# Cross-attention on one core: three low parts of each head and a halved normalisation on GpSimd, and a last key chunk of full width

## The chip, the cores and the metric

The kernel runs on one core of a Trainium2 chip. The metric is the device time of one execution in microseconds (us), the median of several runs.

## The reference, cut to what matters

Two batches, 1024 queries, hidden size 640 in 8 heads of 80, and 2048 context rows of which the last 4 are "tokens" with a path of their own. What is computed:

```
query = hidden @ Wq; keyt = enc @ Wk; valt = enc @ Wv        # enc: 2044 rows
hs = softmax(query keyt^T / sqrt(80)) valt, per head          # (2, 1024, 640)
ca_hs2 = a small attention over the 4 tokens                  # (2, 1024, 640)
out = (hs + ca_hs2) @ Wout + b_out + hidden
```

All of it in float32. The kernel reaches that with float32r operands: each is split into a high part (rounded) and a low part (what is left), and a product is the sum of three matmuls, high x high, high x low and low x high.

## The kernel before, in words

Four stages follow each other on every engine: `project` (queries, keys and values of both batches, written to DRAM in high and low parts), `tokens` (the small attention), `attend` (the large attention) and `output`.

`attend` is 16 heads (g = 0 to 15, both batches) of 16 key chunks (t = 0 to 15) of 128 keys; n = 16 g + t. The last chunk of a head has 124 keys (`keys(n)`, LASTK), since the 4 token rows are no keys here. For each n:

- TensorE (PE) computes the scores of chunk n + 2 (`scores`, L1311: four matmuls of 512 columns, two from the operands called a, two from b) into one of two PSUM tiles, then the values product of chunk n (`values`, L1330: six matmuls, four with `prob_hi` as the moving operand and two with `prob_lo`). Between them stand, in every n up to t = 12 and later ones of the next head, two matmuls for the row maxima of a head one or two ahead (`score_piece`, L243: queries x 512 keys; the fourth key block has 508).
- ScalarE (ACT) takes the exponential twice: the rounded `prob_hi` (L1249) and the exact `probs` (L1254).
- VectorE (DVE) subtracts them to get `prob_lo` (`make_low`, L1186, two inputs in SBUF) and reduces each maxima matmul from PSUM (`max_piece`, L259). There are two `prob_lo` buffers and two PSUM halves for maxima.

At n with t = 12, the maxima of the next head are complete. DVE reduces them (L267, L269), makes `prob_lo` of chunk 13 (L1186), and copies the row that PE turned with an identity matrix (L249, L261). SyncE (SP) then sends this row, `mrow`, into row 112 of the next head's b operand (`shift`, L229). The scores of the next head's chunk 0, which PE computes at t = 14, are the first to read it, and `scores` waits for it (`neg_in`) ahead of its first matmul.

The result of a head leaves PSUM through ACT (`take`, L1263) into `o_raw`. SP sends its last row, the denominators, across partitions (`spread`, L282), DVE inverts them (L276), SP writes them to DRAM and reads them back into 80 rows (`rbc`, L285, L290), and GpSimd (POOL) multiplies (`normalise`, L297). SP writes the product to DRAM (`put`, L304). GpSimd also splits `Wout` in ten pieces (L1221, L1225), one in each of heads 1 to 10.

What SP issues in head g stands in this order, each behind its waits:

```
load_a(g + 2); load_b(g + 1); spread(g - 1)
wait pv_done(g * KT); load_v(g + 1)
put(g - 1)            # waits for norm_done
shift(g + 1)          # waits for mx_done
```

`normalise(g - 1)` is written at t = 11 in GpSimd's loop, but nothing there makes GpSimd wait for chunk 11: it runs as soon as `rbc` has arrived.

In the last head the maxima are over, and from t = 6 on DVE also splits the head outputs that are already in DRAM for the output stage (`early_split`: L1415 and L1419, ten pairs).

Of the kernel before, what the change touches and what calls it, by code (L numbers as in the profile page):

```python
# [14 lines left out]
P = 128  # L15
# [29 lines left out]
EARLY = 4  # L45
POOL_T = ()
WARM = 10
SPLIT_AT = 1
SLOTS = (1, 2, 0, 3)
# [36 lines left out]
class Scope:  # L86
# [27 lines left out]
    def sem(self, name):  # L114
        return self.sems.enter_context(self.nc.semaphore(name))


class Heads:
# [6 lines left out]
    def __init__(self, s, spare, spare2, b1, eye, mrow):  # L125
# [13 lines left out]
        self.neg_in = [sem(f"at_neg_in{p}") for p in range(2)]  # L139
        self.v_in = [sem(f"at_v_in{p}") for p in range(2)]  # L140
        self.one_done, self.kb_ones = sem("at_one"), sem("at_kb_ones")
        self.mx_full, self.mx_done = sem("at_mx_full"), sem("at_mx_done")
# [61 lines left out]
    def load_b(self, sp, scratch, g):  # L204
# [3 lines left out]
        for dst, src in (  # L208
# [5 lines left out]
            sp.dma_start(dst, src).then_inc(self.qkb_in[g % 2], 16)  # L214

    def load_v(self, sp, scratch, g):

        for i, src in enumerate((scratch["vh"], scratch["vl"])):
            sp.dma_start(self.v_s[g % 2][:, i, :, 0:DA].bitcast(F32), src[g].rearrange("p (t d) -> p t d", d=DA)
                         ).then_inc(self.v_in[g % 2], 16)  # L220
# [11 lines left out]
    def score_piece(self, pe, mx_ps, g, k):  # L232

        n = g * STEPS + k
        to = mx_ps[n % 2]
        if k == 0:
            self.a_loaded(pe, g)
        if n >= 2:
            pe.wait_ge(self.mx_done, n - 1)
        if k < MXN:  # L240
            qt, c = divmod(k, SKV // CH)
            w = min(CH, SK - c * CH)
            pe.matmul(to[:, 0:w], self.queries_a(g)[:, qt * P:(qt + 1) * P], self.keys_a(g)[:, c * CH:c * CH + w],  # L243
                      start=True, stop=True).then_inc(self.mx_full, 1)
        else:
            if g == 0:
                pe.wait_ge(self.eye_done, 1)
            pe.wait_ge(self.neg_done, g + 1)
            pe.matmul(to[0:ST, 0:P], self.mneg[:, g % 2, :], self.eye[:], start=True, stop=True  # L249
                      ).then_inc(self.mx_full, 1)  # L250
# [27 lines left out]
    def spread(self, eng, scratch, g):  # L278
# [9 lines left out]
        if g:  # L288
            eng.wait_ge(self.norm_done, g)
        eng.dma_start(self.rbc[:, None, :], scratch["rden"][None, g:g + 1, :].to_broadcast([D, 1, SQ])  # L290
                      ).then_inc(self.rbc_in, 16)

    def normalise(self, pool, g):

        p = g % 2
        pool.wait_ge(self.rbc_in, (g + 1) * 16)
        pool.tensor_tensor(self.o_raw[p][0:D, :], self.o_raw[p][0:D, :], self.rbc[:], ALU.mult  # L297
                           ).then_inc(self.norm_done, 1)
        pool.wait_ge(self.norm_done, g + 1)

    def put(self, eng, scratch, g):
        p = g % 2
        eng.wait_ge(self.norm_done, g + 1)
        eng.dma_start(scratch["hs"][g * D:(g + 1) * D, :], self.o_raw[p][0:D, :]).then_inc(self.hs_out[p], 16)  # L304
# [455 lines left out]
def tokens(nc, outer, kept, at, written, evicted, d, scratch):  # L760


    with ExitStack() as stack:
# [66 lines left out]
        def sync(sp):  # L830
# [14 lines left out]
            sp.dma_start(onehot_f, d["onehot"]).then_inc(oh_in, 16)  # L845
            sp.wait_ge(at.kb_ones, 3)
            at.load_b(sp, scratch, 0)
            at.load_v(sp, scratch, 0)
            at.load_a(sp, scratch, 1)
# [293 lines left out]
def attend(nc, outer, kept, at, wout, tokens_end, d, scratch):  # L1143
# [4 lines left out]
    with ExitStack() as stack:  # L1148
# [65 lines left out]
        def gpsimd(pool):  # L1214
# [16 lines left out]
            for n in range(N):  # L1231
                g, t = divmod(n, KT)
                if n + 1 < N and on_pool[n + 1]:
                    make_low(pool, n + 1, pl_pool)
                if t == 6 and 1 <= g <= 2 * MC:
                    split_wout(g - 1)
                if t == 11 and g:
                    at.normalise(pool, g - 1)
            pool.wait_ge(wout_lo, MC)
# [36 lines left out]
        def vector(dve, early_split):  # L1276
# [5 lines left out]
            for n in range(N):  # L1282
# [10 lines left out]
                if t == 3 and g:  # L1293
                    at.invert(dve, g - 1)
                if g == G - 1:
                    early_split(dve, t)

        def tensor(pe):
            def scores(n, between):

                g, t = divmod(n, KT)
                r = keys(n)
                if t == 0:
# [5 lines left out]
                for a, y, first in ((at.keys_a(g), at.queries_a(g), True), (at.keys_b(g), at.queries_b(g), False)):  # L1309
                    for u in range(2):  # L1310
                        mm = pe.matmul(s_ps[n % 2][0:r, u * CH:(u + 1) * CH], a[:, t * P:t * P + r],  # L1311
                                       y[:, u * CH:(u + 1) * CH], start=first, stop=not first)
                    if first:
                        between()
                mm.then_inc(s_full, 1)

            def values(n, between):
                g, t = divmod(n, KT)
                r = keys(n)
                if t == 0:  # L1320
# [3 lines left out]
                for m, (a, y) in enumerate(((hi, ph[n % PB]), (lo, ph[n % PB]), (hi, pl[n % PL]))):  # L1324
                    if m == 2:
                        wait_low(pe, n)
                    for u in range(2):
                        if t == 0 and m == 0 and g:
                            pe.wait_ge(at.o_act, 2 * (g - 1) + u + 1)
                        mm = pe.matmul(wide[3][:, u], a[0:r, t, :], y[0:r, u * CH:(u + 1) * CH],  # L1330
                                       start=t == 0 and m == 0, stop=t == KT - 1 and m == 2)
# [33 lines left out]
def output(nc, outer, kept, at, wout, d, scratch, out):  # L1365
# [5 lines left out]
    with ExitStack() as stack:  # L1371
# [75 lines left out]
        def gpsimd(pool):  # L1447
# [6 lines left out]
            for n in range(2):  # L1454
                add_bias(n)
            at.normalise(pool, G - 1)
            for n in range(2, NT_OUT):
# [236 lines left out]
```

## Time and profile before

| | |
|---|---|
| median of 3 runs | 1198.0 us (1197.47 to 1198.24) |
| the profiled execution: its own time | 1197.68 us |
| its span | 1195.7 us |
| PE busy | 1187.4 us, 99% |
| DVE busy | 870.3 us, 73% |
| ACT busy | 680.9 us, 57% |
| POOL busy | 112.3 us, 9% |

The span is what the profiler saw from the first to the last instruction; the time is measured around it. Busy time of PE counts the modelled ends of pipelined matmuls, so it hides short gaps: the distance between the starts of neighbouring matmuls tells more.

### The profile page before, as it was taken

How to read it: one execution, taken by the hardware profiler on the slowest of the kernel's cores; microseconds unless marked ns; L12 is line 12 of the kernel's file. 1: busy time of each engine (PE TensorE's matmuls, PEld its weight loads, DVE VectorE, ACT ScalarE, POOL GpSimd, SP SyncE). 2: the span in 40 equal slices, each digit the busy share in tenths (PEclk: the TensorE clock that was granted, in tenths of full speed). 3: DMA queues.
4: the chain of work that ended last, by engine and by line, in shares of the span. 5: the costliest groups of instructions: out<-in, count | busy, mean ns of one | idle time of the engine just before them, and what ended most of it. 6: DMA issues, size and time to landing. Idle time of an engine off the chain costs nothing.

```text
span 1195.7 us, 14839 instructions
## 1 busy us (share of the span) xinstructions
PE 1187.4 (99%) x5649; PEld 965.9 (81%) x5649; DVE 870.3 (73%) x1226; ACT 680.9 (57%) x797; POOL 112.3 (9%) x78
## 2 busy tenths in 40 slices
PE   9999999999999999999999999999999999999999
PEld 7888888788666677888888888888888888888998
DVE  7468625771144389999999999999999999996551
ACT  5323433222644467777677677777777777778210
POOL 1100000011000010110110110110100000000233
PEclk9999999999999999999999999999999999999999
DMA  8975785593920084353454454445446436422263
GB/s 311 355 269 177 263 303 212 219 328 106 306 45 1 1 199 100 93 141 100 105 129 101 114 118 114 116 103 126 111 96 145 109 78 159 130 68 67 81 228 132
DMA packets 139377, 178.09 MB, mean 149 GB/s; under 512 B 79705, under 2 KB 97113, under 8 KB 135466
## 3 DMA queue, kind: packets, MB, share of 16 engines
q1 hardware_dynamic: 131690, 156.36, 45.8%
q10 hardware_dynamic: 4752, 10.55, 2.6%
q0 software_dynamic: 2864, 10.24, 2.6%
q8 instruction: 44, 0.72, 0.3%
q14 instruction: 27, 0.22, 0.1%
HBM read 113.72 MB, written 63.24 MB: 148 GB/s over the span
## 4 chain that ended last, share of the span: by engine, by line
PE 96%; DVE 1%; DMA 1%; ACT 0%; SPq 0%; issue 0%; DVEq 0%; ACTq 0%
PE at_ps L1330 29%; PE bank L726 20%; PE at_ps L1311 19%; PE at_ps L243 9%; PE acc_t_ps L1091 7%; PE at_ps L1520 6%; PE s_ps L1059 2%; PE bank L703 1%; DMA x_f<-in_xT 1%; PE acc_t_ps L1070 1%; PE f_ps L243 1%; PE f_ps L1012 1%; PE f_ps L1022 0%; DVE prob_lo L1186 0%; PE at_ps L1523 0%; DVE mpart L259 0%
## 5 line engine op out<-in xcount | busy, mean ns | idle before, releaser
L1249 ACT ACTIVATE prob_hi<-at_ps 128x1024 fp32r<-128x1024 f32 (+1 forms) x256 | 263.4, 1029 | 176.7 <-PE at_ps L1311 176.6
L259 DVE TENSOR_REDUCE mpart<-at_ps 128x1 f32<-128x512 f32 x480 | 325.2, 686 | 45.2 <-PE at_ps L243 43.6
L1186 DVE TENSOR_TENSOR prob_lo<-probs,prob_hi 128x1024 fp32r<-128x1024 f32 (+1 forms) x256 | 325.5, 1272 | 20.1 <-ACT probs L1254 19.4
L1330 PE MATMUL at_ps<-prob_hi,v 128*128 128x512 f32 (+1 forms) x1024 | 314.5, 393 | 0.0
L1254 ACT ACTIVATE probs<-at_ps 128x1024 f32<-128x1024 f32 (+1 forms) x256 | 261.7, 1022 | 0.0
L1330 PEld LDWEIGHTS at_ps<-prob_hi,v 128*128 128x128 f32 (+1 forms) x1024 | 191.1, 188 | 43.7 <-ACT x_hi_place L1263 1.7
L243 PE MATMUL at_ps<-a 128*128 128x512 f32 x480 | 188.2, 392 | 0.6 <-DVE mpart L259 0.4
L1330 PE MATMUL at_ps<-prob_lo,v 128*128 128x512 f32 (+1 forms) x512 | 158.5, 391 | 0.4 <-DVE prob_lo L1186 0.4
L1311 PE MATMUL at_ps<-a 128*128 128x512 f32 (+1 forms) x512 | 158.5, 391 | 0.2 <-DVE vw L965 0.2
L1311 PE MATMUL at_ps<-b 128*128 128x512 f32 (+1 forms) x512 | 158.1, 390 | 0.0
L1330 PEld LDWEIGHTS at_ps<-prob_lo,v 128*128 128x128 f32 (+1 forms) x512 | 96.0, 188 | 22.4 <-DVE prob_lo L1186 0.8
L1311 PEld LDWEIGHTS at_ps<-a 128*128 128x128 f32 (+1 forms) x512 | 96.0, 188 | 20.6 <-DVE vw L965 0.5
L1311 PEld LDWEIGHTS at_ps<-b 128*128 128x128 f32 (+1 forms) x512 | 96.0, 188 | 20.0
L243 PEld LDWEIGHTS at_ps<-a 128*128 128x128 f32 x480 | 90.1, 188 | 24.7 <-DVE mpart L259 4.6
L554 ACT ACTIVATE out_hi<-bank 128x512 fp32r<-128x512 f32 x60 | 35.2, 598 | 104.3 <-PE bank L726 104.3
L644 DVE TENSOR_TENSOR out_lo<-bank,out_hi 128x512 fp32r<-128x512 f32 x60 | 40.2, 688 | 51.8 <-ACT out_hi L554 51.7
L726 PE MATMUL bank<-x_hi,wq_store 128*128 128x512 f32 x200 | 64.5, 394 | 0.0
L899 ACT ACTIVATE p<-s_ps 128x768 f32<-128x768 f32 x42 | 34.1, 811 | 49.1 <-PE s_ps L1059 49.1
L726 PE MATMUL bank<-wv_hi,ctx_hi 128*128 128x320 f32 x192 | 60.0, 313 | 1.0 <-DVE out_lo L644 1.0
L626 DVE TENSOR_REDUCE pj_part<-bank 128x1 f32<-128x512 f32 x96 | 59.4, 681 | 0.0
L726 PE MATMUL bank<-wv_hi,ctx_lo 128*128 128x320 f32 x192 | 59.3, 309 | 0.0
L726 PE MATMUL bank<-wv_lo,ctx_hi 128*128 128x320 f32 x192 | 59.3, 309 | 0.0
(159 smaller groups left out, 1341.0 us busy)
## 6 DMA issues: line engine op xcount, KB each, us to landing
v_hi_d<-v_t SPq DMA_DIRECT2D x16, 648.0 KB, 6.3
v_lo_d<-v_t SPq DMA_DIRECT2D x16, 648.0 KB, 8.4
v<-v_hi_d SPq DMA_DIRECT2D x16, 648.0 KB, 5.4
v<-v_lo_d SPq DMA_DIRECT2D x16, 648.0 KB, 7.6
k_hi_d<-out_hi SPq DMA_DIRECT2D x40, 256.0 KB, 4.8
k_lo_d<-out_lo SPq DMA_DIRECT2D x40, 256.0 KB, 6.1
a<-k_hi_d SPq DMA_DIRECT2D x16, 640.0 KB, 7.3
b<-k_hi_d SPq DMA_DIRECT2D x16, 640.0 KB, 10.9
```

The source lines that it names most:

```text
L243: pe.matmul(to[:, 0:w], self.queries_a(g)[:, qt * P:(qt + 1) * P], self.keys_a(g)[:, c * CH:c * CH + w], start=True, stop=True).then_inc(s ...
L259: dve.tensor_reduce(self.mpart[:, g % 2, qt, c:c + 1], at[:, 0:w], AX, ALU.max).then_inc(self.mx_done, 1)
L626: dve.tensor_reduce(part[:, h * KC + kc, u:u + 1], bank[:], AX, ALU.max).then_inc(done, 1)
L644: dve.tensor_tensor(lo[:], bank[:], hi[:].bitcast(F32), ALU.subtract).then_inc(done, 1)
L726: mm = pe.matmul(to, a, y, start=k == 0 and i == 0, stop=k == nk - 1 and i == 2)
L1091: mm = pe.matmul(acc_ps[n % 2], xn[b][:, 2 * j + t, h, :], p1[k % 3][:, t, :], start=j == 0 and t == 0, stop=j == pairs - 1 and t == 1)
L1186: eng.tensor_tensor(pl[n % PL][0:r, :], prob[n % PF][0:r, :], ph[n % PB][0:r, :].bitcast(F32), ALU.subtract).then_inc(sem, 1)
L1249: act.activation(ph[n % PB][0:r, :], s_ps[n % 2][0:r, :], ACT.Exp, scale=SCALE).then_inc(ph_done, 1)
L1254: act.activation(prob[n % PF][0:r, :], s_ps[n % 2][0:r, :], ACT.Exp, scale=SCALE).then_inc(e_done, 1)
L1311: mm = pe.matmul(s_ps[n % 2][0:r, u * CH:(u + 1) * CH], a[:, t * P:t * P + r], y[:, u * CH:(u + 1) * CH], start=first, stop=not first)
L1330: mm = pe.matmul(wide[3][:, u], a[0:r, t, :], y[0:r, u * CH:(u + 1) * CH], start=t == 0 and m == 0, stop=t == KT - 1 and m == 2)
L1520: pe.matmul(ps[:, u, 0:cuts[u + 1] - cuts[u]], a[:, m, tokens_of], y[:, m, cuts[u]:cuts[u + 1]], start=m == 0 and k == 0, stop=False)
```

## The change

`make_low` of chunks 4, 9 and 14 of heads 0 to 14 goes from VectorE to GpSimd (`POOL_T`). `normalise` works on halves of 512 columns, at t = 8 and t = 13, and in front of each GpSimd now waits for the low part of that same chunk (`wait_low(pool, n)`, which for chunks 8 and 13 is VectorE's). `put` and the next `rbc` wait for both halves. The last chunk is computed at full width: scores of 128 keys, values product over 128 rows, maxima matmul of 512 columns; the 4 surplus rows of the values are made zero in DRAM before attention (`close_values`, four small transfers and a wait), while exponentials, low parts and reductions still leave the 4 surplus keys out. The last three of the ten `early_split` pairs go behind the last low part.

```diff
-POOL_T = ()
+POOL_T = (4, 9, 14)
+NORM_AT = (8, 13)
...
+    def close_values(self, sp, scratch):
+
+        rows, tile = slice(LASTK, P), slice((KT - 1) * DA, KT * DA)
+        zeros = self.queries_b(0)[LASTK:P, 0:NH * DA].bitcast(F32).rearrange("p (h d) -> p h d", h=NH)
+        for to in (scratch["vh"], scratch["vl"]):
+            for b in range(B):
+                sp.dma_start(to[b * NH:(b + 1) * NH, rows, tile].rearrange("h p d -> p h d"), zeros
+                             ).then_inc(self.v_closed, 16)
...
-            w = min(CH, SK - c * CH)
-            pe.matmul(to[:, 0:w], self.queries_a(g)[:, qt * P:(qt + 1) * P], self.keys_a(g)[:, c * CH:c * CH + w],
+            pe.matmul(to, self.queries_a(g)[:, qt * P:(qt + 1) * P], self.keys_a(g)[:, c * CH:(c + 1) * CH],
...
         if g:
-            eng.wait_ge(self.norm_done, g)
+            eng.wait_ge(self.norm_done, len(NORM_AT) * g)
...
-    def normalise(self, pool, g):
-
-        p = g % 2
+    def normalise(self, pool, g, u):
+
+        p, w = g % 2, SQ // len(NORM_AT)
+        some = slice(u * w, (u + 1) * w)
         pool.wait_ge(self.rbc_in, (g + 1) * 16)
-        pool.tensor_tensor(self.o_raw[p][0:D, :], self.o_raw[p][0:D, :], self.rbc[:], ALU.mult
+        pool.tensor_tensor(self.o_raw[p][0:D, some], self.o_raw[p][0:D, some], self.rbc[:, some], ALU.mult
                            ).then_inc(self.norm_done, 1)
-        pool.wait_ge(self.norm_done, g + 1)
+        pool.wait_ge(self.norm_done, len(NORM_AT) * g + u + 1)
 
     def put(self, eng, scratch, g):
         p = g % 2
-        eng.wait_ge(self.norm_done, g + 1)
+        eng.wait_ge(self.norm_done, len(NORM_AT) * (g + 1))
...
             sp.wait_ge(at.kb_ones, 3)
+            at.close_values(sp, scratch)
             at.load_b(sp, scratch, 0)
+            sp.wait_ge(at.v_closed, 4 * 16)
             at.load_v(sp, scratch, 0)
...
             for n in range(N):
                 g, t = divmod(n, KT)
+                if t in NORM_AT and g:
+                    wait_low(pool, n)
+                    at.normalise(pool, g - 1, NORM_AT.index(t))
                 if n + 1 < N and on_pool[n + 1]:
                     make_low(pool, n + 1, pl_pool)
                 if t == 6 and 1 <= g <= 2 * MC:
                     split_wout(g - 1)
-                if t == 11 and g:
-                    at.normalise(pool, g - 1)
...
-                if g == G - 1:
+                if g == G - 1 and t < KT - 3:
                     early_split(dve, t)
+            for t in range(KT - 3, KT):
+                early_split(dve, t)
...
-                        mm = pe.matmul(s_ps[n % 2][0:r, u * CH:(u + 1) * CH], a[:, t * P:t * P + r],
+                        mm = pe.matmul(s_ps[n % 2][:, u * CH:(u + 1) * CH], a[:, t * P:(t + 1) * P],
...
-                        mm = pe.matmul(wide[3][:, u], a[0:r, t, :], y[0:r, u * CH:(u + 1) * CH],
+                        mm = pe.matmul(wide[3][:, u], a[:, t, :], y[:, u * CH:(u + 1) * CH],
```

The order on GpSimd over three heads, before (L297 is `normalise`, L1221 and L1225 are pieces of `Wout`):

```order
L297 TENSOR_TENSOR x_hi_place<-x_hi_place,x_f 80x1024 [waits at_rbc_in]
L1221 TENSOR_TENSOR wq_store<-ca_f,wq_store 128x640 [waits at_wout_hi,at_norm]
L297 TENSOR_TENSOR x_f<-x_f 80x1024 [waits at_rbc_in]
L1225 TENSOR_TENSOR wq_store<-ca_f,one 128x640 [waits at_wout_in,at_norm]
L297 TENSOR_TENSOR x_hi_place<-x_hi_place,x_f 80x1024 [waits at_rbc_in]
```

and now, over one head (L1199 is `make_low`, L308 `normalise`, L1234 a piece of `Wout`):

```order
L1199 TENSOR_TENSOR prob_lo<-probs,prob_hi 128x1024 [waits at_pv,at_exp]
L1234 TENSOR_TENSOR wq_store<-ca_f,wq_store 128x640 [waits at_wout_hi]
L308 TENSOR_TENSOR x_f<-x_f 80x512 [waits at_rbc_in,at_pl_dve]
L1199 TENSOR_TENSOR prob_lo<-probs,prob_hi 128x1024 [waits at_pv,at_exp,at_norm]
L308 TENSOR_TENSOR x_f<-x_f 80x512 [waits at_rbc_in,at_pl_dve]
L1199 TENSOR_TENSOR prob_lo<-probs,prob_hi 128x1024 [waits at_pv,at_exp,at_norm]
```

Each normalisation is two instructions of half the columns, each now waits for VectorE's low parts too (`at_pl_dve`), and each has a low part of `prob_lo` behind it.

The order on SP from `put` to the loads of the next head, before (`heads_d` is what `put` writes):

```order
L304 DMA heads_d<-x_hi_place 80x1024 [waits at_norm]
L229 DMA b<-mrow 1x8x128 [waits at_mx_done]
L202 DMA a<-q_hi_d 80x1024 [waits at_s_full]
L202 DMA a<-q_hi_d 48x1024
L202 DMA a<-k_hi_d 80x2048
```

and now:

```order
L315 DMA heads_d<-x_hi_place 80x1024 [waits at_norm]
L240 DMA b<-mrow 1x8x128 [waits at_mx_done]
L204 DMA a<-q_hi_d 80x1024 [waits at_s_full]
L204 DMA a<-q_hi_d 48x1024
L204 DMA a<-k_hi_d 80x2048
```

Nothing moved here: `put` waits for the normalisation (`at_norm`), and the transfer of `mrow` is issued behind it, as before.

The end of the last head on VectorE, before (L1186 is `make_low`, the pairs L1415 and L1419 are `early_split`):

```order
L1186 TENSOR_TENSOR prob_lo<-probs,prob_hi 128x1024 [waits at_pv,at_exp]
L1415 CAST v<-b 128x512
L1419 TENSOR_TENSOR b<-b,v 128x512 [waits o_hi1]
L1186 TENSOR_TENSOR prob_lo<-probs,prob_hi 124x1024 [waits at_pv,at_exp]
L1415 CAST v<-b 128x512
L1419 TENSOR_TENSOR b<-b,v 128x512 [waits o_hi1]
L1415 CAST v<-b 128x512
L1419 TENSOR_TENSOR b<-b,v 128x512 [waits o_hi1]
```

and now (L1199, and the pairs L1429 and L1433):

```order
L1199 TENSOR_TENSOR prob_lo<-probs,prob_hi 128x1024 [waits at_pv,at_exp]
L1199 TENSOR_TENSOR prob_lo<-probs,prob_hi 124x1024 [waits at_pv,at_exp]
L1429 CAST v<-b 128x512
L1433 TENSOR_TENSOR b<-b,v 128x512 [waits o_hi1]
L1429 CAST v<-b 128x512
L1433 TENSOR_TENSOR b<-b,v 128x512 [waits o_hi1]
L1429 CAST v<-b 128x512
L1433 TENSOR_TENSOR b<-b,v 128x512 [waits o_hi1]
```

The last two low parts follow each other directly; three pairs stand behind the last one, where two did.

## Rows read from the trace of the kernel before

**Rows 1.** Page, part 4: shares of the chain that ended last, by engine

```profile
PE 96%; DVE 1%; DMA 1%; ACT 0%; SPq 0%; issue 0%; DVEq 0%; ACTq 0%
```

**Rows 2.** Timeline around a head's end: start us, us, engine, line, operation

```profile
589.27 1.22 DVE L1186 TENSOR_TENSOR prob_lo<-probs,prob_hi 128x1024 fp32r<-128x1024 f32 x1
590.27 1.02 ACT L1254 ACTIVATE probs<-at_ps 128x1024 f32<-128x1024 f32 x1
590.71 0.70 SPq L229 DMA_DIRECT2D b<-mrow  x1
593.63 0.41 PEld L1311 LDWEIGHTS at_ps<-a 128*128 128x128 f32 x2
595.90 0.41 PEld L1330 LDWEIGHTS at_ps<-prob_lo,v 128*128 128x128 f32 x2
```

**Rows 3.** The transfer of mrow: two issues from the timeline, then all of them

```profile
634.78 0.69 SPq L229 DMA_DIRECT2D b<-mrow  x1
678.74 0.70 SPq L229 DMA_DIRECT2D b<-mrow  x1
...
L229 SPq DMA_DIRECT2D b<-mrow x16: 693/698/742, 397.2 to 1075.1; - x16
```

**Rows 4.** Groups of POOL instructions by form: xcount | busy us, mean ns | idle before

```profile
L1450 POOL TENSOR_TENSOR u_place<-u_place 128x640 f32<-128x640 f32 x16 | 26.6, 1663 | 58.8 <-DMA u_place<-in_x 37.6 <-DVE b L1419 21.1
L297 POOL TENSOR_TENSOR x_f<-x_f 80x1024 f32<-80x1024 f32 x8 | 19.2, 2394 | 279.3 <-DMA x_f<-rden_d 279.3
L1221 POOL TENSOR_TENSOR wq_store<-ca_f,wq_store 128x640 fp32r<-128x640 f32 x5 | 12.1, 2429 | 0.4
```

**Rows 5.** Timeline: GpSimd and VectorE at the same time, and PE behind

```profile
571.95 2.40 POOL L297 TENSOR_TENSOR x_hi_place<-x_hi_place,x_f 80x1024 f32<-80x1024 f32 x1 [39.95 <-DMA x_f<-rden_d]
...
572.98 2.45 DVE L1186 TENSOR_TENSOR prob_lo<-probs,prob_hi 128x1024 fp32r<-128x1024 f32 x1
...
576.09 0.50 PE L243 MATMUL at_ps<-a 128*128 128x508 f32 x1
```

**Rows 6.** Timeline of SP: issues of three transfers

```profile
596.43 0.99 SPq L214 DMA_DIRECT2D b<-k_lo_d  x1
600.64 0.53 SPq L282 DMA_DIRECT2D den<-x_f  x1
...
618.43 0.31 SPq L304 DMA_DIRECT2D heads_d<-x_f  x1
```

**Rows 7.** DMA issues in four short stretches (596.4, 600, 611, 1098 us): KB, us to landing

```profile
b<-k_lo_d SPq DMA_DIRECT2D x1, 256.0 KB, 12.1
...
den<-x_f SPq DMA_DIRECT2D x1, 4.0 KB, 8.1
...
rden_d<-rden SPq DMA_DIRECT2D x1, 4.0 KB, 1.4
...
heads_d<-x_hi_place SPq DMA_DIRECT2D x1, 320.0 KB, 2.6
```

**Rows 8.** Timeline of PE: three starts of a score product, and a 508-column piece

```profile
577.33 0.62 PE L1311 MATMUL at_ps<-a 128*128 128x512 f32 x2
...
580.05 0.62 PE L1311 MATMUL at_ps<-a 128*128 128x512 f32 x2
...
581.64 0.39 PE L243 MATMUL at_ps<-a 128*128 128x508 f32 x1
...
582.78 0.62 PE L1311 MATMUL at_ps<-a 128*128 128x512 f32 x2
```

**Rows 9.** Timeline at the end of the last head, in brackets the idle time before

```profile
1116.84 0.74 PE L1330 MATMUL at_ps<-prob_lo,v 124*128 124x512 f32 x2 [0.36 <-DVE prob_lo L1186]
...
1118.22 0.69 DVE L1419 TENSOR_TENSOR b<-b,v 128x512 fp32r<-128x512 f32 x1
1119.17 3.10 POOL L1450 TENSOR_TENSOR u_place<-u_place 128x640 f32<-128x640 f32 x2 [21.07 <-DVE b L1419]
```

**Rows 10.** Timeline of SP: its last issues before attention, and the next one

```profile
328.64 5.74 SPq L756 DMA_DIRECT2D ca<-ntop  x8
397.19 0.74 SPq L229 DMA_DIRECT2D b<-mrow  x1
```

More of the change, by code:

```diff
@@ L140, in __init__ @@
         self.v_in = [sem(f"at_v_in{p}") for p in range(2)]
+        self.v_closed = sem("at_v_closed")
         self.one_done, self.kb_ones = sem("at_one"), sem("at_kb_ones")
@@ L234, in score_piece @@
         n = g * STEPS + k
-        to = mx_ps[n % 2]
+        to = mx_ps[n % 2][:]
         if k == 0:
@@ L1301, in scores @@
                 g, t = divmod(n, KT)
-                r = keys(n)
                 if t == 0:
@@ L1318, in values @@
                 g, t = divmod(n, KT)
-                r = keys(n)
                 if t == 0:
@@ L1455, in gpsimd @@
                 add_bias(n)
-            at.normalise(pool, G - 1)
+            for u in range(len(NORM_AT)):
+                at.normalise(pool, G - 1, u)
             for n in range(2, NT_OUT):
```

## The prediction, made before the changed kernel ran

> **What bounds the kernel now.** I read the page first: the chain of work that ended last is PE for 96% of the span [rows 1]. A change helps only if PE's matmuls come closer together, and harms if PE has to wait. So I looked for what PE waits for, and for what it will wait for.
>
> PE's rhythm: with twelve matmuls of 512 columns in a chunk, the score product starts at 577.33 and at 580.05, 2.72 us per chunk, 0.227 us per matmul [rows 8]. Sixteen chunks make 43.5 us. The transfer of `mrow` goes once per head, so its issues measure heads: 634.78 to 678.74 is 43.96 us, and the last eleven, from 590.71 [rows 2] to 1075.1 [rows 3], make 44.04 each. PE thus loses about 0.4 to 0.5 us in 44. Whatever VectorE is freed from, no more than this comes back: some 7 us in 15 heads.
>
> The second thing is the slack at a head's end. `mrow` is issued at 590.71, and PE loads the first weights of the next head at 593.63 [rows 2]. A transfer of 4 KB with nothing ahead of it lands 1.4 us after issue [rows 7], so `mrow` lands near 592.1, and 1.5 us of slack are left.
>
> **The wait behind `put`: the largest term.** `put(g - 1)` stands on SP ahead of `mrow`. Before, the normalisation ran when `rbc` had come, early in the head: `put` was issued at 618.43 [rows 6], 16 us ahead of the `mrow` of 634.78 [rows 3], and cost nothing. Now its second half waits at t = 13 for the low part of chunk 13. That is the VectorE row at 589.27, which ends at 590.49 [rows 2]. From there:
>
> - GpSimd wakes. After VectorE's pair that ends at 1118.22 + 0.69 = 1118.91, GpSimd starts at 1119.17 [rows 9]: 0.26 us.
> - Half a normalisation. The whole takes 2.39 us, and an addition of 640 columns 1.66 [rows 4]. Half of 2.39 is 1.20; the line through both gives 2.39 - 512 x 1.9 ns = 1.42. I take 1.3. So it ends near 592.05.
> - SP issues `put` at 592.1, and `mrow` after it, 0.31 us [rows 6] and a little later, near 592.45, instead of at 590.71.
> - `put` moves 320 KB, which land 2.6 us after issue at the best [rows 7]: 594.7. Does `mrow` overtake it? `den`, also 4 KB, issued at 600.64 behind b's `k_lo` of 596.43 [rows 6], took 8.1 us, until 608.7, and `k_lo`, at 12.1, landed at 608.5 [rows 7]. The small one came after the large one, whereas with nothing ahead it takes 1.4. So `mrow` should land with `put`, near 594.7, 1.05 us after PE wants it.
>
> I take 1.0 us. The lower bound is no queueing: 592.45 + 1.4 = 593.85, 0.2 us. The upper, a slower `put` by another 0.4 us, gives 1.4. What stands behind PE's wait is all of PE: scores of the next head, then values of chunk 14, so nothing covers it. It occurs with `put(0)` to `put(13)` ahead of the `mrow` of heads 2 to 15, 14 times: **+14.0 us**, bounds 2.8 and 20.
>
> The Trainium skill (DMA: Bandwidth & Descriptors, Queues, rings and completion order) says that descriptors on one DMA engine are taken in ring order and that a completion increment lands after every earlier write of that DMA engine, but also that completion is not first in, first out for an issuing engine, since a small transfer may use few of the sixteen. By its first half the term is 14; where `mrow` sits on DMA engines that finish their share of `put` early, it is nearer to the lower bound. The `den` row speaks for the first.
>
> **The low parts on GpSimd.** No row shows this form on GpSimd. The nearest by columns is the normalisation, two inputs and 1024 columns, 2.39 us; the nearest by form is L1221, a subtraction into float32r of 640 columns in 2.43 us [rows 4], which scaled to 1024 would be 3.89. L1221 starts behind a normalisation, while VectorE's low part that was held up by it is still running, as in [rows 5], so it contains a wait; I take 2.4. The one of chunk 14 starts after the half, at 592.1, and ends at 594.5. PE loads weights for it at 595.90 [rows 2], even without the wait above: 1.4 us to spare. Chunk 9 is the same without the delay; chunk 4 has nothing in front, and the piece of `Wout` runs behind it. VectorE sheds 3 x 1.22 us per head, but PE is not waiting for it. **0**, at worst 0.4 per head where 3.89 is true.
>
> **Less collision.** Now the whole normalisation starts at 571.95 for 2.40 us, and VectorE's low part that starts at 572.98 takes 2.45 instead of 1.22 [rows 5]: it is held until GpSimd is done, and the next maxima matmul of PE is late at 576.09. That is part of the 44.04 against 43.96. In the new order GpSimd's operations lie just behind a low part of VectorE, in front of a chunk whose low part VectorE no longer makes, so the next one on VectorE comes more than 2 us later. 14 x 0.08 = **-1.1 us**, bounds 0 and -2.
>
> **Full widths.** A chunk with a 508-column piece takes 580.05 to 582.78, 2.73 us, against 2.72 [rows 8]; the piece itself is no shorter. Eight such pieces in a head give 0.1 us, and the 124-row matmuls at the head's end lie in what else is lost, up to 0.4. I take 0.2 in each of 15 heads: **-3.0 us**, bounds -1.0 and -6. The reductions stay at 508, and the surplus work costs no time in matmuls of the same columns.
>
> **The end of the last head.** PE idles 0.36 us for the last low part, which stands behind `early_split` [rows 9]; three pairs go behind it: **-0.4**. The pairs end about when they did, and the output stage has PE work before it needs them. **The start:** `close_values` sits on SP where everything is issued by 334.4, with the next issue at 397.19 [rows 10], so a few us more there cost nothing; that cover goes only if it takes tens.
>
> **Sum.** Against the profiled execution's own time, 1197.7: +14.0 - 1.1 - 3.0 - 0.4 = +9.5, so 1207.2. The median of the runs stands 0.3 above that execution, so **1207.5 us**.
>
> **Rivals.**
> 1. *`mrow` is not held behind `put`.* For: the lower bound, 0.2 us per head. Against: the `den` row. 14 x 0.2 - 4.5 = -1.7, so 1196.3, and 1193 where the widths give their bound. This is the other side. It decides at a wait of 0.3 us per head: below that the gains win. Chance 0.18, of which 0.10 below 1195.6.
> 2. *A wait of about 0.4 us*, since the half is 1.2 and the wake-up shorter, and `mrow` passes part of `put`: 14 x 0.4 - 4.5, so 1199.1. Chance 0.09.
> 3. *The low part on GpSimd takes 3.89.* Then one started at 592.1 ends at 596.0, 0.1 late for 595.90 [rows 2], and chunk 9's, which has no delay of PE ahead of it, up to 0.5 late; 15 x 0.5 = 7.5 on top, 1215. Against: the wait in L1221. Chance 0.06.
> 4. *The two engines still collide*, three times a head in place of once. By the price of today, 45 x 0.08 = 3.6 on top, 1211. The Trainium skill (SBUF — State Buffer, Who interferes with whom) says that an operation of VectorE with two inputs in SBUF and one of GpSimd that reads SBUF exclude each other for a whole instruction, whichever starts first, and rows 5 agree: 2.45 against 1.22. Chance 0.05.
>
> **How the numbers follow.** The forecast has 0.62, by itself 1202 to 1213. A measurement here tells 0.2%, 2.4 us, from no change. Faster: 0.10 from rival 1 and 0.01 elsewhere, 0.11. Same (1195.6 to 1200.4): the rest of rival 1 and most of rival 2, 0.16. Slower: 0.73. The range, 1195.5 to 1213.5, leaves out the far ends of rivals 1 and 3.
>
> **What would show it.** Right: PE's first score product of heads 2 to 15 idles about 1 us, for the transfer of `mrow`; that transfer is issued 0.35 us behind `put`, near 1.7 us later in the head than now; heads last about 44.8 us. GpSimd's low parts take 2.4 us, and PE does not wait for them; VectorE's low parts keep to 1.22; score products around the fourth key block start 2.72 apart. Wrong: `mrow` landing 1.4 us after its issue with `put` still under way, GpSimd's half done before 591, or a wait of PE at L1199 or ahead of `close_values`.

## The result, and the profile after

The median of five runs is 1210.16 us (1209.93 to 1211.52), beside 1197.9 us for the kernel before on the same chip (1197.47 to 1198.24): a ratio of 1.0109, interval 1.0097 to 1.0122 (the two medians alone give 1.0102). So the change makes the kernel about 1% slower, which is clear of the noise. The profiled execution took 1210.16 us for a span of 1208.3, against 1197.68 and 1195.7.

The page of the changed kernel: span; busy time, share and instructions by engine; the chain's shares; then two groups of instructions.

```profile
span 1208.3 us, 14875 instructions
...
PE 1188.5 (98%) x5649; PEld 965.9 (80%) x5649; DVE 816.1 (68%) x1181; ACT 680.6 (56%) x797; POOL 214.2 (18%) x139
...
PE 85%; DVE 8%; DMA 4%; issue 2%; ACT 1%; SPq 0%; POOL 0%; DVEq 0%; ACTq 0%
...
L1326 PE MATMUL at_ps<-a 128*128 128x512 f32 x512 | 159.3, 392 | 12.7 <-DMA b<-mrow 12.5
...
L1199 POOL TENSOR_TENSOR prob_lo<-probs,prob_hi 128x1024 fp32r<-128x1024 f32 x45 | 108.1, 2402 | 241.2 <-ACT probs L1268 239.0
```

VectorE was freed of 54 us and GpSimd took on 102, and neither makes the kernel faster. What shows is in the chain and in the row of the score product (L1326): it now idles 12.7 us, 12.5 of them for the transfer of `mrow`, and the chain that ended last spends 15% of its length outside PE where it spent 4% [rows 1]. That 15% is the path back from the waits, and not time lost; the span grew by 1%.

PE's waits for that transfer: us in total, times, longest.

```profile
PE at_ps L1326 <- DMA b<-mrow: 12.5, 14, 1.8
```

One of the 14, in time order, with VectorE's low part of chunk 13 first.

```profile
590.49 1.23 DVE L1199 TENSOR_TENSOR prob_lo<-probs,prob_hi 128x1024 fp32r<-128x1024 f32 x1
...
591.79 1.29 POOL L308 TENSOR_TENSOR x_hi_place<-x_hi_place,x_f 80x512 f32<-80x512 f32 x1 [9.38 <-DVE prob_lo L1199]
...
593.11 0.31 SPq L315 DMA_DIRECT2D heads_d<-x_hi_place  x1
593.17 2.39 POOL L1199 TENSOR_TENSOR prob_lo<-probs,prob_hi 128x1024 fp32r<-128x1024 f32 x1
...
593.47 0.70 SPq L240 DMA_DIRECT2D b<-mrow  x1
...
594.62 0.61 PE L1344 MATMUL at_ps<-prob_lo,v 128*128 128x512 f32 x2
...
596.04 0.70 PE L1326 MATMUL at_ps<-a 128*128 128x512 f32 x2 [0.80 <-DMA b<-mrow]
```

Read it from top to bottom. GpSimd wakes 0.07 us behind the low part, takes 1.29, SP issues `put` and 0.36 us later `mrow`. PE's last pair of values starts at 594.62, so at 0.227 us per matmul the score product was due at 595.08; it starts at 596.04, 0.96 late. That pair also takes 0.70 instead of 0.61, so a wait costs about 1.05 us. (I call a *period* the distance from PE's product with the identity in one head to that in the next: 44.87 to 44.99 from heads 1 to 13, and 43.94 to 44.31 there before. Experiment 1, without the waits, has 43.82; the difference, 1.07, is the price used below.) From the issue of `mrow` to PE's start it is 596.04 - 593.47 = 2.57 us. `put` lands at 593.11 + 2.6 = 595.7, and `mrow` just behind it: in the trace the last count of its semaphore (the counter that PE waits for) comes at 595.82. The 1.4 us of the prediction is no measure for `mrow`: it is that of another 4 KB transfer, `rden`, which goes to DRAM [rows 7]. In the kernel before, with nothing ahead, `mrow`'s own last count came 1.82 us after its issue, here 2.35.

The last of the 14 is twice as long. Same rows, one head before the end:

```profile
1084.42 1.23 DVE L1199 TENSOR_TENSOR prob_lo<-probs,prob_hi 128x1024 fp32r<-128x1024 f32 x1
...
1085.72 1.29 POOL L308 TENSOR_TENSOR x_f<-x_f 80x512 f32<-80x512 f32 x1 [9.39 <-DVE prob_lo L1199]
...
1087.05 0.31 SPq L315 DMA_DIRECT2D heads_d<-x_f  x1
...
1087.40 0.70 SPq L240 DMA_DIRECT2D b<-mrow  x1
...
1087.64 0.61 PE L1344 MATMUL at_ps<-prob_lo,v 128*128 128x512 f32 x2
...
1090.07 0.70 PE L1326 MATMUL at_ps<-a 128*128 128x512 f32 x2 [1.82 <-DMA b<-mrow]
```

From VectorE's low part to the issue of `mrow` it is 2.98 us both times, but PE's last values pair comes 3.22 us behind that low part and not 4.13. No head follows the next one whose maxima PE would have to compute, so four matmuls, 0.9 us, are missing on its way. The score product was due at 1087.64 + 2 x 0.227 = 1088.09. The price of this wait is 1090.07 - 1088.09 + 0.08 = 2.06 us. Together 13 x 1.07 + 2.06 = 16.0 us.

The rest of the change does what it says. The pieces for the maxima around the fourth key block now all start 2.72 apart:

```profile
577.44 0.39 PE L253 MATMUL at_ps<-a 128*128 128x512 f32 x1
...
580.16 0.39 PE L253 MATMUL at_ps<-a 128*128 128x512 f32 x1
...
582.88 0.39 PE L253 MATMUL at_ps<-a 128*128 128x512 f32 x1
```

### The profile page after: what moved, and what is told of

Same layout as the page of the kernel before. It is cut to its first block, busy times and chain, and to the rows that moved or that the text cites. A ratio compares the mean times of both kernels' runs of the same rounds, so it can differ in the third digit from the quotient of the medians.

```text
span 1208.3 us, 14875 instructions
## 1 busy us (share of the span) xinstructions
PE 1188.5 (98%) x5649; PEld 965.9 (80%) x5649; DVE 816.1 (68%) x1181; ACT 680.6 (56%) x797; POOL 214.2 (18%) x139
## 4 chain that ended last, share of the span: by engine, by line
PE 85%; DVE 8%; DMA 4%; issue 2%; ACT 1%; SPq 0%; POOL 0%; DVEq 0%; ACTq 0%
PE at_ps L1344 23%; PE bank L737 20%; PE at_ps L1326 16%; PE at_ps L253 8%; PE acc_t_ps L1104 7%; PE at_ps L1535 6%; DVE prob_lo L1199 4%; DMA b<-mrow 3%; DVE mpart L269 3%; PE s_ps L1072 2%; PE bank L714 1%; DMA x_f<-in_xT 1%; PE acc_t_ps L1083 1%; PE f_ps L253 1%; PE f_ps L1025 1%
## 5 line engine op out<-in xcount | busy, mean ns | idle before, releaser
L1344 PE MATMUL at_ps<-prob_hi,v 128*128 128x512 f32 x1024 | 313.4, 392 | 0.0
L1199 DVE TENSOR_TENSOR prob_lo<-probs,prob_hi 128x1024 fp32r<-128x1024 f32 (+1 forms) x211 | 258.6, 1226 | 23.1 <-ACT probs L1268 22.4
L1344 PEld LDWEIGHTS at_ps<-prob_hi,v 128*128 128x128 f32 x1024 | 191.0, 188 | 44.2 <-ACT x_hi_place L1277 1.9
L253 PE MATMUL at_ps<-a 128*128 128x512 f32 x480 | 187.9, 391 | 0.5 <-DVE mpart L269 0.5
L1326 PE MATMUL at_ps<-a 128*128 128x512 f32 x512 | 159.3, 392 | 12.7 <-DMA b<-mrow 12.5
L1344 PE MATMUL at_ps<-prob_lo,v 128*128 128x512 f32 x512 | 158.0, 390 | 0.3 <-DVE prob_lo L1199 0.3
L1326 PE MATMUL at_ps<-b 128*128 128x512 f32 x512 | 157.8, 389 | 0.0
L1199 POOL TENSOR_TENSOR prob_lo<-probs,prob_hi 128x1024 fp32r<-128x1024 f32 x45 | 108.1, 2402 | 241.2 <-ACT probs L1268 239.0
L1326 PEld LDWEIGHTS at_ps<-a 128*128 128x128 f32 x512 | 95.0, 188 | 37.0 <-issue 18.0
L1344 PEld LDWEIGHTS at_ps<-prob_lo,v 128*128 128x128 f32 x512 | 96.0, 188 | 21.1 <-DVE prob_lo L1199 0.7
L1326 PEld LDWEIGHTS at_ps<-b 128*128 128x128 f32 x512 | 96.1, 188 | 19.9
L253 PEld LDWEIGHTS at_ps<-a 128*128 128x128 f32 x480 | 90.1, 188 | 22.4 <-DVE mpart L269 2.4
```

What stands on the lines that cost most here:

```text
L253: pe.matmul(to, self.queries_a(g)[:, qt * P:(qt + 1) * P], self.keys_a(g)[:, c * CH:(c + 1) * CH], start=True, stop=True).then_inc(self.mx ...
L1199: eng.tensor_tensor(pl[n % PL][0:r, :], prob[n % PF][0:r, :], ph[n % PB][0:r, :].bitcast(F32), ALU.subtract).then_inc(sem, 1)
L1326: mm = pe.matmul(s_ps[n % 2][:, u * CH:(u + 1) * CH], a[:, t * P:(t + 1) * P], y[:, u * CH:(u + 1) * CH], start=first, stop=not first)
L1344: mm = pe.matmul(wide[3][:, u], a[:, t, :], y[:, u * CH:(u + 1) * CH], start=t == 0 and m == 0, stop=t == KT - 1 and m == 2)
```

## The experiments

The edits stand against the changed kernel where nothing else is said. The theory: all of the loss is `mrow` standing behind `put` on SP, which makes its issue late and puts 320 KB ahead of it. Rivals: the low parts on GpSimd cost time; the halves cost time where they lie; the wait is a matter of a late issue and not of the transfer ahead. Ratios are to the kernel before, run beside each.

**1. `mrow` ahead of `put`.** In the changed kernel the two change places on SP; nothing else.

```diff
-                at.put(sp, scratch, g - 1)
                 if g + 1 < G:
                     at.shift(sp, g + 1)
+                at.put(sp, scratch, g - 1)
```

> The changed kernel with one edit: on SP, the transfer of mrow is issued ahead of put. Theory (mrow waits behind a put that the late second half holds back): the 14 waits of PE for mrow, 13 gaps of about 1.2 us and one of 2.2, disappear, some 16 us, so 1210.2 - 16 = 1194 us, and heads take about 43.8 us. Rival (the waits come from GpSimd's low parts or from a collision of GpSimd and VectorE): nothing changes, 1210.

Measured: 1194.13 us, 0.9973 (0.9963 to 0.9983), faster than both kernels; span 1192.3. The timeline:

```profile
589.70 1.29 POOL L308 TENSOR_TENSOR x_hi_place<-x_hi_place,x_f 80x512 f32<-80x512 f32 x1 [9.40 <-DVE prob_lo L1199]
...
589.83 0.69 SPq L240 DMA_DIRECT2D b<-mrow  x1
...
591.01 0.32 SPq L315 DMA_DIRECT2D heads_d<-x_hi_place  x1
591.06 2.40 POOL L1199 TENSOR_TENSOR prob_lo<-probs,prob_hi 128x1024 fp32r<-128x1024 f32 x1
...
592.75 0.41 PEld L1326 LDWEIGHTS at_ps<-a 128*128 128x128 f32 x2
```

`mrow` goes out while GpSimd still works on the half, and PE does not wait for it in any head: periods 43.80 to 43.84 from the second on, 1.07 below the changed kernel. The halves and the low parts on GpSimd are all still there. So 16.0 us of span hang on one line of SP's order, and without it the change is worth -3.4 us of span (-3.2 by the medians), where the forecast had -4.5.

**2. A fifth of `put` ahead of `mrow`.** The issue of `mrow` stays as late as in the changed kernel; only the bytes ahead of it go from 320 to 64 KB. (A second semaphore, left out here, lets ScalarE and SP wait for both parts.)

```diff
-                at.put(sp, scratch, g - 1)
+                at.put(sp, scratch, g - 1, 0, 16)
                 if g + 1 < G:
                     at.shift(sp, g + 1)
+                at.put(sp, scratch, g - 1, 16, D)
```

> The changed kernel, put cut in two: 16 of its 80 rows are sent ahead of mrow, as before, the other 64 behind it. SP issues mrow at the same point as in the changed kernel. Theory (mrow queues behind put's bytes on the DMA engines): with a fifth of the bytes ahead it lands near 1.5 to 1.8 us after its issue in place of 2.3, so each wait shrinks by 0.5 to 0.8 us, the 14 by 8 to 10 us: about 1201. Rival (the delay is all in the late issue, and the bytes ahead do not matter): the waits stay near 1.1 us, 1210.

Measured: 1203.17 us, 1.0047 (1.0032 to 1.0063); span 1201.4. The timeline (line numbers are one to four higher here), then the landing of `put`'s first piece (KB, us):

```profile
592.24 0.31 SPq L317 DMA_DIRECT2D heads_d<-x_hi_place  x1
592.59 0.72 SPq L241 DMA_DIRECT2D b<-mrow  x1
593.35 0.57 SPq L317 DMA_DIRECT2D heads_d<-x_hi_place  x1
...
594.68 0.70 PE L1330 MATMUL at_ps<-a 128*128 128x512 f32 x2 [0.31 <-DMA b<-mrow]
```

```profile
heads_d<-x_hi_place SPq DMA_DIRECT2D x1, 64.0 KB, 1.9
```

`mrow` is issued 0.35 us behind the piece of `put`, as in the changed kernel, and PE starts 2.09 us after its issue, not 2.57. Periods 44.38 to 44.42: a wait costs 0.57 instead of 1.07, and a theory of the late issue alone, which would give no difference, falls.

How the other 0.57 divides can be read from the DMA rows of two traces. Each covers 2 us from the issue of `mrow`, in 40 slices of 0.05 us; a digit is the busy share in tenths. First the kernel before, where nothing stands ahead, then this run:

```profile
DMA  0000000000000000000000000002000000000000
...
DMA  0000000009994403332000000002100000000007
```

The eight packets of `mrow` (512 B each) are the digits at the 28th slice in both; the last digit of this run is the second piece of `put`. Alone they start 1.34 us after the issue, here 1.36: `put`'s 64 KB are through by then and hold nothing up. The last count of the semaphore comes 1.82 us after the issue alone and 1.84 here, and PE starts 0.25 later, so 2.09 us is what `mrow` needs with nothing in its way. In the changed kernel its packets start 1.67 us after the issue and the last count comes at 2.34 (medians over the heads).

So the late issue alone costs 0.57 of each 1.07, and the bytes ahead 0.5. Over the span, 1201.4 - 1192.3 = 9.1 of the 16.0 us belong to the late issue and 6.9 to the bytes. Both come from `mrow` standing behind `put`.

**3. The second half at t = 8**, with `put` still ahead of `mrow`.

```diff
-NORM_AT = (8, 13)
+NORM_AT = (6, 8)
```

> The changed kernel with the halves at t = 6 and 8 in place of 8 and 13; put stays ahead of mrow. Theory (only the time of the second half matters): put is issued near t = 9, mrow at its old time, no wait of PE: 1194 as with the swap. Rival (the order on SP costs by itself, or a low part of GpSimd without a half in front of it changes something): stays above 1200.

Measured: 1197.48 us, 1.0001 (0.9992 to 1.001). The wait for `mrow` is gone, yet the time is 3.3 us above experiment 1, which it was expected to match. Heads 11 to 14 have 43.79 to 43.84, but heads 1 to 10 have 44.1 and 44.4 in turn. Those are the heads with a piece of `Wout`, and in them:

```profile
571.83 1.29 POOL L308 TENSOR_TENSOR x_hi_place<-x_hi_place,x_f 80x512 f32<-80x512 f32 x1 [5.18 <-DVE prob_lo L1199]
573.20 1.25 POOL L1238 TENSOR_TENSOR wq_store<-ca_f,one 128x640 fp32r<-128x640 f32 x1
573.25 2.28 DVE L1199 TENSOR_TENSOR prob_lo<-probs,prob_hi 128x1024 fp32r<-128x1024 f32 x1
...
576.19 0.50 PE L253 MATMUL at_ps<-a 128*128 128x512 f32 x1
```

The half of t = 6 and the piece of `Wout`, also written at t = 6, follow each other directly on GpSimd. VectorE's low part at 573.25 comes 0.05 us behind the second of them and takes 2.28 us, 1.06 more than alone; it ends 1.08 us after GpSimd's 574.45. PE's piece at 576.19 is stretched as at 576.09 in the kernel before [rows 5]. The Trainium skill (SBUF — State Buffer, Who interferes with whom) has the two engines exclude each other for a whole instruction; both rows agree.

**4. That piece of `Wout` at t = 3**, on top of 3.

```diff
-                if t == 6 and 1 <= g <= 2 * MC:
+                if t == 3 and 1 <= g <= 2 * MC:
                     split_wout(g - 1)
```

> The kernel of e3 (halves at t = 6 and 8), with GpSimd's piece of Wout written at t = 3, so that it runs right behind the low part of chunk 4 and no longer behind the first half. Theory (in e3 ten heads lose 0.27 or 0.57 us because the piece of Wout, right behind the half, holds VectorE's low part): the ten heads return to 43.8 us, -3.5 us, so 1194. Rival (a half at t = 6 itself is in the way): stays near 1197.5.

Measured: 1193.56 us, 0.9971 (0.9961 to 0.9981), span 1191.6. Periods 43.79 to 43.83 in every head from the second on. The miss of experiment 3 was this collision. By its ratio it stands level with experiment 1; both beat the kernel before and the changed one. Its periods are those of experiment 1 too; the 0.7 us of span between them lie behind the last identity product (42.71 us to the output stage, against 43.30), and experiment 9 returns to them.

**5. The halves alone**, without low parts on GpSimd: the kernel before with `NORM_AT = (8, 13)`, the wait in front, and the old widths.

```diff
+NORM_AT = (8, 13)
...
+                if t in NORM_AT and g:
+                    wait_low(pool, n)
+                    at.normalise(pool, g - 1, NORM_AT.index(t))
...
-                if t == 11 and g:
-                    at.normalise(pool, g - 1)
```

> The kernel before with one part of the change: halves at t = 8 and 13, each behind VectorE's low part of that chunk; no low part on GpSimd, old widths, old place of the last splits. VectorE now makes the low part of chunk 14, and GpSimd's half meets it less than a microsecond later at the most. Theory: the same 14 waits for mrow, +16 us, less about 1 us for fewer collisions: 1213. Rival (the waits need the low parts on GpSimd): 1198.

Measured: 1214.01 us, 1.014 (1.0126 to 1.0153), periods 45.04 to 45.27.

```profile
592.38 1.29 POOL L299 TENSOR_TENSOR x_hi_place<-x_hi_place,x_f 80x512 f32<-80x512 f32 x1 [11.96 <-issue]
...
593.70 0.31 SPq L306 DMA_DIRECT2D heads_d<-x_hi_place  x1
...
594.05 0.69 SPq L230 DMA_DIRECT2D b<-mrow  x1
...
596.63 0.70 PE L1314 MATMUL at_ps<-a 128*128 128x512 f32 x2 [0.83 <-DMA b<-mrow]
```

The wait is the same without any low part on GpSimd: it needs only the half held to chunk 13 and `put` ahead of `mrow`.

**6. The widths alone** (with `close_values`), on the kernel before.

```diff
-            w = min(CH, SK - c * CH)
-            pe.matmul(to[:, 0:w], self.queries_a(g)[:, qt * P:(qt + 1) * P], self.keys_a(g)[:, c * CH:c * CH + w],
+            pe.matmul(to, self.queries_a(g)[:, qt * P:(qt + 1) * P], self.keys_a(g)[:, c * CH:(c + 1) * CH],
...
```

> The kernel before with the full widths alone (with the zeroed values and their four transfers). Theory: the 5 ns by which the matmuls behind each 508-column or 124-row one are late disappear, 0.15 us a head, 15 heads, -2.2 us: 1195.2 against 1197.35. Rival (the widths are worth nothing, and what the swap gains is fewer collisions): 1197.4. Either way no loss from the zeroing transfers.

Measured: 1195.24 us, 0.9986 (0.9978 to 0.9995). The 14 periods add up to 614.54 us instead of 616.86, so by the two traces the widths give 2.3; the ratio by itself leaves anything from 0.6 to 2.6 us. The first identity product is at 456.99 against 457.17: `close_values` costs nothing.

**7. GpSimd's low parts, halves and experiment 1's order**, with old widths and old `early_split`: experiment 5 with this.

```diff
-POOL_T = ()
+POOL_T = (4, 9, 14)
...
-                at.put(sp, scratch, g - 1)
                 if g + 1 < G:
                     at.shift(sp, g + 1)
+                at.put(sp, scratch, g - 1)
```

> The kernel before with the low parts of chunks 4, 9, 14 on GpSimd and the halves, and with put behind mrow; old widths, old place of the last splits. Theory: no wait for mrow, fewer collisions, -1.1 us: 1196.2. With e6 this should add up to the kernel of e1 (1194.1). Rival (most of the gain of e1 is freed VectorE time): 1194.5 or below.

Measured: 1196.80 us, 1.000 (0.9991 to 1.0009). It was expected at 1196.2. Its periods add up to 615.72, 1.1 less than before. I put that down to fewer collisions: in the kernel before, 15 low parts of VectorE take 1.8 us or more, one per normalisation, and here none takes over 1.7. But from the last identity product to the output stage it takes 44.13 us and not 43.38:

```profile
1111.02 1.35 POOL L299 TENSOR_TENSOR x_hi_place<-x_hi_place,x_f 80x512 f32<-80x512 f32 x1 [10.61 <-issue]
...
1111.26 1.66 DVE L1422 TENSOR_TENSOR b<-b,v 128x512 fp32r<-128x512 f32 x1
...
1114.12 0.73 PE L1333 MATMUL at_ps<-prob_lo,v 128*128 128x512 f32 x2 [0.30 <-DVE prob_lo L1188]
...
1116.32 0.73 PE L1333 MATMUL at_ps<-prob_lo,v 124*128 124x512 f32 x2 [0.54 <-DVE prob_lo L1188]
```

In the last head VectorE has `early_split` beside the low parts. Each of the two halves holds a split of 0.69 us, which takes 1.66 (the one of t = 13 is shown), and the last low parts come late.

**8. `early_split` back in its old place**, on top of experiment 1.

```diff
-                if g == G - 1 and t < KT - 3:
+                if g == G - 1:
                     early_split(dve, t)
-            for t in range(KT - 3, KT):
-                early_split(dve, t)
```

> The kernel of e1 with the last three split pairs back in their old place, inside the loop. Theory (VectorE, 2.2 us of work in each 2.27 us chunk of the last head, cannot catch up the 1 us that each of GpSimd's two halves holds it): PE waits longer at the last low parts, as in e7, +0.7 us in the stretch from the last identity matmul to the output stage, 44.0 us in place of 43.3; 1194.9. Rival (the place of the pairs does not matter): 1194.1, 43.3 us.

Measured: 1195.00 us, 0.9978 (0.9968 to 0.9987); from the last identity product to the output stage 44.11 us against 43.30 in experiment 1. So moving three pairs is worth 0.8 us, and in the changed kernel the halves' collisions in the same head take it back, 0.75 us by experiment 7.

**9. The last head's second half at t = 10**, on top of experiment 1.

```diff
-                if t in NORM_AT and g:
+                at_t = NORM_AT if g < G - 1 else (8, 10)
+                if t in at_t and g:
                     wait_low(pool, n)
-                    at.normalise(pool, g - 1, NORM_AT.index(t))
+                    at.normalise(pool, g - 1, at_t.index(t))
```

> The kernel of e1 (put behind mrow), and in the last head the second half of the normalisation at t = 10 in place of 13. Theory (in the last head this half, at t = 13, holds a split of VectorE by 1 us, and the low part behind it comes late for PE): the wait of PE at the last low parts, 0.3 to 0.5 us, goes; 1193.7. Rival (VectorE is late there for its own work): 1194.1.

Measured: 1194.14 us, 0.9976 (0.9968 to 0.9985), the same as experiment 1. VectorE, then PE behind its last low parts:

```profile
1102.55 1.66 DVE L1434 TENSOR_TENSOR a<-a 128x512 fp32r<-128x512 f32 x1
...
1110.72 2.35 DVE L1199 TENSOR_TENSOR prob_lo<-probs,prob_hi 128x1024 fp32r<-128x1024 f32 x2
```

```profile
1111.99 0.73 PE L1345 MATMUL at_ps<-prob_lo,v 128*128 128x512 f32 x2 [0.30 <-DVE prob_lo L1199]
```

The second stretched split only moves to 1102.55; the first, from the half of t = 8, is at 1097.18 as before. From there to the last low parts VectorE never idles: a low part and a pair repeat every 2.2 us (1106.32, 1108.53, 1110.72), and a chunk of PE is ten matmuls there, 2.27 us, so 0.06 us per chunk is all that it can catch up of the 0.97 that each costs. My expectation that PE's wait would go was wrong. It does go in experiment 4, whose halves lie at t = 6 and 8 in this head too: only one split is stretched there, PE has no wait at the last low parts, and the stretch to the output stage takes 42.71 us in place of 43.30.

**10. The kernel before with its whole normalisation held to chunk 13**: twice the half, to see whether the wait grows by what the theory says.

```diff
-                if t == 11 and g:
+                if t == 13 and g:
+                    wait_low(pool, n)
                     at.normalise(pool, g - 1)
```

> The kernel before with its whole normalisation at t = 13, behind VectorE's low part of chunk 13 (no halves, no low parts on GpSimd). Theory (PE's wait is the chain low part 13, normalisation, put, mrow): the normalisation takes 2.4 us in place of 1.3, so each of the 14 waits grows from 1.1 by 1.1 us to about 2.2; against e4 (1214.0) 14 x 1.1 = 15.4 us more: 1229. Rival (the wait is set by something else near t = 13): near 1214.

Measured: 1243.69 us, 1.0382 (1.0331 to 1.0434), 15 more than expected. The waits are as expected, two us each (idle time in all, times, longest):

```profile
PE at_ps L1312 <- DMA b<-mrow: 27.8, 14, 3.0
```

But heads came in two kinds, 46.1 us and 47.7. In the second kind the granted clock falls. Three stretches behind the wait of one such head (after the length: busy us and instructions of PE, PEld, DVE, ACT and POOL, granted clock, DMA share, GB/s), then PE's rows:

```profile
603.50:604.50 1.00, 1.00 (x6) 0.80 (x5) 0.48 (x1) 0.02 (x1) 0.00 (x0) 1.00 1.23 336
604.70:608.10 3.40, 3.40 (x10) 2.63 (x9) 1.75 (x3) 1.72 (x2) 0.00 (x0) 0.53 1.01 236
608.50:612.00 3.50, 3.50 (x17) 2.71 (x16) 2.97 (x4) 2.57 (x4) 0.00 (x0) 1.00 1.01 219
```

```profile
603.05 0.70 PE L1312 MATMUL at_ps<-a 128*128 128x512 f32 x2 [1.89 <-DMA b<-mrow]
...
605.36 1.05 PE L1331 MATMUL at_ps<-prob_hi,v 128*128 128x512 f32 x2
606.21 1.06 PE L1331 MATMUL at_ps<-prob_lo,v 128*128 128x512 f32 x2
```

After an idle of 1.9 us and about 1.5 us of work, the clock goes from 2.4 to 1.2 GHz for about 3.4 us; eight matmuls start 0.43 us apart in place of 0.227, and the head loses 1.6 us more. In the profiled execution (1245.69 us) this happened in 10 of 14 heads, 16 us in all, which is the whole miss. The four executions differ, 1238 to 1251 us with granted clocks of 0.992 to 0.981. The waits' own term, 14 x 2.15 = 30, held.

## Why the prediction was right, and where it was off

By its steps:

- **The wait behind `put`** was forecast at 1.0 us, 14 times. Mechanism, place and releaser are as it put them: experiment 1 removes the wait with one change of order, experiment 5 has it without the rest of the change, experiment 2 halves it with fewer bytes ahead. Thirteen waits cost 1.07. That this is so near 1.0 is in part luck, as sizes within it were off and cancelled. GpSimd's wake-up is 0.07 us, not 0.26, so `mrow` is issued 0.2 us earlier than reckoned. PE was due 0.2 later than reckoned: the prediction took the weight load at 593.63 for it, and the matmul behind it started at 593.86. Against both, `mrow` is seen 2.57 us after its issue, where the prediction had 2.25. The step that failed is the count of equal waits: the fourteenth costs 2.06, since PE has four maxima matmuls fewer ahead of it. That was to be seen in the kernel's text (`score_piece` stops when no head is left), and the prediction took one head for all. 16.0 instead of 14.0.
- **The lower bound of that wait**, 0.2 us, was wrong too. It let `mrow` land 1.4 us after issue, the time of a transfer to DRAM; `mrow` with nothing ahead reaches PE after 2.09. So the slack of the kernel before was 1.1 us and not 1.5, and rival 1, `mrow` not held at all, is worth about 0.57 us per head and not 0.2: a slower kernel still, as experiment 2 shows (1203.17), and not the other side. A row of the kernel before could have told: `den`, 4 KB into SBUF like `mrow`, issued at 1118.72 with nothing ahead (KB, us to landing):

```profile
den<-x_f SPq DMA_DIRECT2D x1, 4.0 KB, 2.0
```

- **The low parts on GpSimd**: forecast 2.4 us and free; 2.402 measured over 45, and PE never waits for one. The 3.89 us scaled from the `Wout` row would have been wrong; that row contained a wait, as the prediction argued.
- **Less collision**: forecast -1.1, measured -1.1 (experiment 7).
- **Full widths**: forecast -3.0, measured -2.3 over 14 heads (experiment 6). The term was mis-sized, within its bounds, and this is the least certain of the sizes.
- **The end of the last head**: forecast -0.4. The move by itself gives 0.8, but the two halves of that head lie on VectorE's splits and take 0.75 (experiments 7 and 8); about -0.1 is left. The prediction looked for collisions with low parts alone and not with the splits that VectorE does in this head only.
- **`close_values`**: 0, as forecast (experiment 6).

The sum of what was measured, +16.0 - 1.1 - 2.3 - 0.1 = +12.5, meets the spans' 12.6 (1208.3 - 1195.7). The forecast said +9.5: 2.0 too little for the waits, 1.0 too much for the gains.

Of the rivals, a transfer that overtakes `put` (the first two) is out: `mrow` is complete 0.08 us behind `put` and 0.5 us later than alone. The Trainium skill (DMA: Bandwidth & Descriptors, Queues, rings and completion order) has descriptors taken in ring order on each DMA engine, and the 4 KB behind 320 KB agree with it. The run with 64 KB ahead does not bear on it, since those packets were through 0.2 us before `mrow`'s began. The slow low part is out by 2.402. Collisions three times a head did not come: in the changed kernel VectorE's low parts keep 1.22 us but for six, five of them with a piece of `Wout`.

## What to carry to other kernels

When an operation is held to a later point, follow every transfer that its result releases and look at what stands behind that transfer on the issuing queue: a 4 KB row that PE needs was issued late because it stood behind a 320 KB write that nobody needed soon, and then took 2.57 us in place of 2.09 because of its bytes. Take the time of a transfer alone from that same transfer, and not from another of its size. Put the transfer that someone waits for first; here it turned +12.6 us into -3.4. Count such a wait head by head, since first and last heads lack work that covers it elsewhere, and check where an engine's moved pieces fall on the other's two-input operations.

## What was not expected of the hardware

- A single idle of PE of 1.9 us (2.0 and 3.0 for the last two), among matmuls otherwise unbroken, was followed in 10 of 14 cases by some 3.4 us at 1.2 GHz (experiment 10). In the profiled execution of the changed kernel the 13 idles of 0.8 to 0.9 us and the one of 1.8 left the clock at 1.00 throughout. (One other execution of it, of 1209.7 us of span, has a mean clock of 0.999; no trace shows where.) What makes 10 of the 14 differ from the other four stays open.
- A transfer of 4 KB took different times by its kind: `mrow`, from SBUF into SBUF, had its last count 1.82 us after issue, and `den`, of the same kind, landed after 2.0; `rden`, to DRAM, took 1.4 [rows 7].
- Narrower matmuls are no faster here, and their neighbours are slower. In the kernel before, the matmul behind a 508-column piece starts 0.225 us after it, and the three behind that 0.231 to 0.233 instead of 0.227; those of 124 keys have 0.230 to 0.237. Widening them to the full tile, with the surplus values zero, gave 2.3 us in 14 heads (experiment 6).
- A low part of VectorE (1.22 us alone) that starts while GpSimd is at work ends about 1.08 us after GpSimd's end, wherever in GpSimd's operation it started. It did so 1.03 us into it [rows 5] and 0.05 us into it, where the meeting cost 1.06 us (experiment 3).
